# Eight buffers for the ternary units, four projections placed in the weight loads, and later early sums

**Profiler page.** The page is one execution under the profiler, slowest core; times in us unless marked ns, Lnnn a source line. Parts: engine busy times, 40 slices in busy tenths (PEclk is TensorE's granted clock), DMA queues, the critical chain, the costliest instruction groups (busy, mean ns, idle before and its releaser), DMA issues.

```text
span 1991.6 us, 40301 instructions; the slowest of 8 cores (1959.9 to 1991.6 us)
## 1 busy us (share of the span) xinstructions
PE 1876.2 (94%) x14818; PEld 1031.2 (52%) x14882; DVE 1208.6 (61%) x1836; ACT 945.1 (47%) x1261; POOL 385.4 (19%) x476
## 2 busy tenths in 40 slices
PE   4799999999998978999999999999999999999997
PEld 4577776766666633444444444444444444444443
DVE  0366665776876757976556556556556556556553
ACT  1466666566665633335335344434444444344340
POOL 2011121332221136401111111112112112111110
PEclk9899999999998989999999999999999999999999
DMA  9978897677776634264463573663653654644636
GB/s 143 221 247 274 257 276 211 181 239 224 218 192 191 202 91 127 48 158 108 136 151 103 150 148 87 168 135 88 163 136 93 159 131 108 162 119 116 148 87 178
DMA packets 260193, 317.38 MB, mean 159 GB/s; under 512 B 176928, under 2 KB 201632, under 8 KB 255904
## 3 DMA queue, kind: packets, MB, share of 16 engines
q1 hardware_dynamic: 210720, 193.14, 37.2%
q0 software_dynamic: 49280, 121.65, 23.6%
HBM read 251.82 MB, written 37.75 MB: 145 GB/s over the span
## 4 chain that ended last, share of the span: by engine, by line
PE 85%; DMA 7%; DVE 3%; issue 2%; ACT 1%; POOL 1%; another core or an unknown queue 0%; SPq 0%; DVEq 0%; POOLq 0%; ACTq 0%
PE pb L793 24%; PE pb L885 15%; PE pb L609 11%; PE pS L793 7%; PE pb L622 4%; PE pb L723 4%; PE pb L733 3%; PE pD L885 3%; PE pS L885 3%; PE pD L793 2%; DMA wk_sb<-wk 2%; DMA p0in<-wu 1%; PE pb L656 1%; PE pb L852 1%; DMA p0in<-wd 1%
## 5 line engine op out<-in xcount | busy, mean ns | idle before, releaser
L885 PE MATMUL pb<-ring,hqT 128*128 128x512 fp8e4 x1408 | 390.9, 379 | 0.0
L542 POOL TENSOR_TENSOR ht<-ht,hq 128x512 f32<-128x512 f32 x112 | 141.7, 1265 | 476.5 <-ACT hq L1448 476.5
L793 PE MATMUL pb<-wgs,xA 128*128 128x512 fp8e4 x896 | 230.0, 379 | 0.0
L885 PEld LDWEIGHTS pb<-ring,hqT 128*128 128x128 f16 x1408 | 137.7, 98 | 166.9 <-issue 3.1
L1469 ACT ACTIVATE ht<-ht,cons,qm 128x1024 f32<-128x1024 f32 x128 | 148.6, 1231 | 95.4 <-DVE qm L1165 88.9
L1110 DVE TENSOR_TENSOR ht<-pb,ht 128x512 f32<-128x512 f32 x128 | 88.4, 691 | 149.0 <-ACT ht L1429 98.8
L609 PE MATMUL pb<-xTb,wq_sb 128*128 128x128 bf16 x2048 | 131.9, 230 | 46.2 <-DMA wq_sb<-wq 23.2
L793 PE MATMUL pb<-wus,xS 128*128 128x512 fp8e4 x672 | 172.5, 379 | 0.0
L1429 ACT ACTIVATE ht<-pb,cons,xsc 128x512 f32<-128x512 f32 x128 | 99.4, 777 | 144.4 <-PE pb L793 103.3
L1173 DVE TENSOR_SCALAR hq<-ht 128x1024 f16<-128x1024 f32 x128 | 87.3, 693 | 123.0 <-DMA hqT<-hq 89.6
L1145 DVE TENSOR_REDUCE amp<-ht 128x1 f32<-128x1024 f32 x128 | 154.9, 1210 | 1.8
(11 more groups left out here) (151 smaller groups left out, 3084.4 us busy)
## 6 DMA issues: line engine op xcount, KB each, us to landing
ring<-w_hbm SPq DMA_DIRECT2D x128, 512.0 KB, 4.3
x_c<-x SPq DMA_DIRECT2D x32, 512.0 KB, 7.7
s_hbm<-x_c SPq DMA_DIRECT2D x32, 512.0 KB, 6.1
p0in<-wd POOLq DMA_DIRECT2D x32, 512.0 KB, 6.4
p0in<-wg POOLq DMA_DIRECT2D x32, 512.0 KB, 6.6
p0in<-wu POOLq DMA_DIRECT2D x32, 512.0 KB, 6.7
s1x<-s_hbm SPq DMA_DIRECT2D x32, 512.0 KB, 3.7
r2t<-s_hbm SPq DMA_DIRECT2D x32, 512.0 KB, 5.5
```

Of the source, the lines that this page charges most:

```text
L542: eng.tensor_tensor(hsl, hsl, gsc[p % 2], ALU.mult).then_inc(p_m1, 1)
L793: mm = eng.matmul(bank[:], xo[:, x0 + ic * 128:x0 + (ic + 1) * 128], wsb[:, w0 + ic * step:w0 + ic * step + 512], start=first and ic == 0, ...
L885: mm = eng.matmul(bk[r][:], hqT[k][:, kt * 128:(kt + 1) * 128], ring[l % 4][:, wo_:wo_ + 512], start=(kt == 0), stop=(kt == 31))
```

**Starting point.**

- time, median of 3: 1983.36 us (1982.15 to 1983.75)
- profiled execution, its own time: 1993.09 us
- span of its slowest core (core 0): 1991.6 us
- spans of the 8 cores: 1959.9 to 1991.6 us
- busy: TensorE (PE): 1876.2 us, 94%
- busy: VectorE (DVE): 1208.6 us, 61%
- busy: ScalarE (ACT): 945.1 us, 47%
- busy: GpSimd (POOL): 385.4 us, 19%
- chain that ended last: TensorE 85%, DMA 7%, VectorE 3%, issue 2%

**Computes.**

```python
def attention(x, W_q, W_k, W_v, W_o):          # H=16 heads of 64, per sequence
    q, k, v = x @ W_q, x @ W_k, x @ W_v
    def step(carry, qkv):
        S_K, C_QV, G = carry
        q_t, k_t, v_t = qkv
        G = G + k_t[:, None] * (k_t @ C_QV)[None, :]
        S_K = S_K + k_t[:, None] * k_t[None, :]
        C_QV = C_QV + q_t[:, None] * v_t[None, :]
        return (S_K, C_QV, G), q_t @ (S_K @ C_QV - G)
    return scan(step, zeros, (q, k, v)) @ W_o

def weight_quant(w):                            # ternary weights
    scale = 1.0 / clip(mean(abs(w)), 1e-05)
    return clip(round(w * scale), -1, 1) / scale
def act_quant(x):                               # 8 bits per row
    scale = 127.0 / clip(max(abs(x), axis=-1), 1e-05)
    return clip(round(x * scale), -128, 127) / scale
def bitlinear(x, w):
    return act_quant(x) @ weight_quant(w)

x = layernorm(x + attention(x))                 # x: (8, 4096, 1024)
h = silu(bitlinear(x, w_gate)) * bitlinear(x, w_up)     # 1024 -> 4096
x = layernorm(x + bitlinear(h, w_down))                 # 4096 -> 1024
```

**Change tried.**

- Ternary units are loaded into eight buffers: the four of before, and four parts of wus and wgs that are not written yet; from unit 72 on only the four of before are used. The quantised w_down units have eight places, in wgs, where before they had four of their own. GpSimd waits for unit u - 1, stores it if it belongs to w_down, and issues the load of the next unit of that buffer.
- Every second unit is quantised on ScalarE (48 of 96), where it was every third (32 of 96).
- Q of chunks 0 to 3 is projected in step -2, K of chunk 0 in step -2 and K of chunks 1 to 3 in step -1; steps 0 and 1 project no Q and K. Q of chunk 3 and K of chunks 2 and 3 lie in parts of wus. The second load of transposed x comes before those of Wk, where it came between the two halves of Wv.
- In steps up to 2 the first sum of ScalarE comes at the step's end, where it came ahead of the copies of K.

```diff
@@ -75,12 +75,17 @@
 def on_act(u):
-    return u % 3 == 2
+    return u % 2 == 1
 def q_chunks(i):
-    return [0, 1] if i == -2 else [] if i == -1 else [i + 2] if i + 2 < NC else []
+    return [0, 1, 2, 3] if i == -2 else [i + 2] if 2 <= i < NC - 2 else []
+
+
+def k_chunks(i):
+
+    return [0] if i == -2 else [1, 2, 3] if i == -1 else [i + 2] if 2 <= i < NC - 2 else []
 def bank_table():
@@ -99,7 +104,8 @@
         for c in q_chunks(i):
             use("Q", c, 2)
         use("B", i + 1, 4)
-        use("K", i + 2, 2)
+        for c in k_chunks(i):
+            use("K", c, 2)
         if i >= NC - 2:
             use("G", 2 * (i - NC + 2), 1)
             use("P", 2 * (i - NC + 2), 1)
@@ -157,7 +163,7 @@
         d_wq, d_wk, d_wv, d_wo = sems("d_wq", 2), sems("d_wk", 2), sems("d_wv", 2), sems("d_wo", 2)
         d_xT = sems("d_xT", 2)
         d_x, d_s1 = sems("d_x", 3), sems("d_s1", 3)
-        d_p0, d_w8 = sems("d_p0_", NP0), sems("d_w8_", 4)
+        d_p0, d_w8 = sems("d_p0_", 2 * NP0), sems("d_w8_", 8)
         d_ps = sems("d_ps", NPS)
         d_s1l, d_xop = sem("d_s1l"), sems("d_xop", 2)
         d_ring, d_r2, d_y = sems("d_ring", 4), sems("d_r2_", 2), sems("d_y", 2)
@@ -223,7 +229,7 @@
         wo_sb = E1(nc.sbuf_tensor("wo_sb", [128, 8 * D], BF16))
         p0in = [E1(nc.sbuf_tensor(f"p0in{i}", [128, D], F32)) for i in range(NP0)]
         p0lo = E1(nc.sbuf_tensor("p0lo", [128, D], BF16))
-        p0w8 = [E1(nc.sbuf_tensor(f"p0w8_{i}", [128, D], FP8)) for i in range(4)]
+        p0acc = E1(nc.sbuf_tensor("p0acc", [128, 48], F32))
         p0sum = E1(nc.sbuf_tensor("p0sum", [128, 3], F32))
         x_c = [E1(nc.sbuf_tensor(f"x_c{i}", [C, D], F32)) for i in range(3)]
         xTb = [E1(nc.sbuf_tensor(f"xTb{i}", [128, 2 * D], BF16)) for i in range(2)]
@@ -268,10 +274,16 @@
         gsc = [hq[i].ap().bitcast(F32) for i in range(2)]
-        p0acc = p0w8[3].ap().bitcast(F32)[:, 0:48]
         ones = p0lo.ap().bitcast(F32)[:, 0:128]
+        q_c = [qT[c % 3] for c in range(NC)]
+        k_c = [kT[c % 2] for c in range(NC)]
+        q_c[3], k_c[2], k_c[3] = (wus.ap().bitcast(BF16)[:, 8192 + 1024 * b:9216 + 1024 * b]
+                                  for b in range(3))
         psum_in = [t.ap().bitcast(F32)[:, k * 2048:(k + 1) * 2048]
                    for t in (wgs, wus) for k in range(4)][:NPS]
+        p0ins = [t[:] for t in p0in] + [t.ap().bitcast(F32)[:, o:o + D] for t in (wus, wgs)
+                                        for o in (6144, 7168)]
+        p0w8 = [wgs[:, 16384 + b * D:16384 + (b + 1) * D] for b in range(8)]
         NSQ = sum(on_act(u) for u in range(96))
         def sum_done(k):
@@ -283,19 +295,42 @@
             return ((s_w8 if on_act(u) else v_w8),
                     sum(on_act(u) == on_act(m) for m in range(u + 1)))
+        def p0_buf(u):
+
+            return u % (2 * NP0) if u < 72 else u % NP0
+
+        def p0_uses(u):
+
+            return sum(p0_buf(m) == p0_buf(u) for m in range(u + 1))
+
+        def p0_next(u):
+
+            return [m for m in range(u + 1, 96) if p0_buf(m) == p0_buf(u)][:1]
+
         def w8_buf(u):
-            return (2 if on_act(u) else 0) + (unit_done(u)[1] - 1) % 2
+            return (4 if on_act(u) else 0) + (unit_done(u)[1] - 1) % 4
         def w8_uses(u):
-            return (unit_done(u)[1] + 1) // 2
+            return (unit_done(u)[1] + 3) // 4
+
+        def w8_room(e, u):
+
+            if u < 32:
+                e.wait_ge(d_w8[w8_buf(u)], 16 * (w8_uses(u) - 1))
+            if u >= 64:
+                for m in range(32):
+                    e.wait_ge(d_w8[w8_buf(m)], 16 * w8_uses(m))
+            if u >= 80:
+                for m in (69, 70, 71):
+                    e.wait_ge(*unit_done(m))
         def w8_out(u):
             wi, b, ss = unit_of(u)
             if wi == 2:
-                return p0w8[w8_buf(u)][:]
+                return p0w8[w8_buf(u)]
             return (wgs, wus)[wi][:, (ss * 8 + b) * D:(ss * 8 + b + 1) * D]
@@ -308,8 +343,7 @@
             for i in range(3):
                 e.wait_ge(d_s1[i], 16 * ((32 - i + 2) // 3))
             for u in range(32):
-                if u + 6 >= 32:
-                    e.wait_ge(d_w8[w8_buf(u)], 16 * w8_uses(u))
+                e.wait_ge(d_w8[w8_buf(u)], 16 * w8_uses(u))
         UNITS_OF_PIECE = [[unit_done(32 + 16 * (p // 2) + k) for k in (13, 14, 15)]
                           for p in range(8)]
@@ -473,29 +507,30 @@
                               in_=sum_block(W3, k)).then_inc(d_ps[k % NPS], 16)
             def unit_load(u):
-                if u >= 96:
-                    return
+                if u in (6, 7):
+                    e.wait_ge(*sum_done(45))
                 wi, b, ss = unit_of(u)
-                if u >= NP0:
-                    done = u - NP0
-                    ws, wn = unit_done(done)
-                    e.wait_ge(ws, wn)
-                    if done < 32:
-                        eng.dma_start(out=w8_hbm[:, done * D:(done + 1) * D],
-                                      in_=p0w8[w8_buf(done)][:]
-                                      ).then_inc(d_w8[w8_buf(done)], 16)
-                eng.dma_start(out=p0in[u % NP0][:],
+                eng.dma_start(out=p0ins[p0_buf(u)],
                               in_=W3[wi][b * 128:(b + 1) * 128, ss * D:(ss + 1) * D]
-                              ).then_inc(d_p0[u % NP0], 16)
+                              ).then_inc(d_p0[p0_buf(u)], 16)
+
+            def unit_out(u):
+                e.wait_ge(*unit_done(u))
+                if u < 32:
+                    eng.dma_start(out=w8_hbm[:, u * D:(u + 1) * D], in_=p0w8[w8_buf(u)]
+                                  ).then_inc(d_w8[w8_buf(u)], 16)
+                for m in p0_next(u):
+                    unit_load(m)
             def pump(i):
                 for k in sums_at(i):
                     sum_load(k + NPS - 1)
                 if i == 13:
-                    for u in range(NP0 - 1):
+                    for u in range(2 * NP0):
                         unit_load(u)
                 for u in quants_at(i):
-                    unit_load(u + NP0 - 1)
+                    if u > 0:
+                        unit_out(u - 1)
             def rsqrt(c):
@@ -543,10 +578,9 @@
             xT_load(0)
             w_load(d_wq, wq_sb, wq_d)
+            xT_load(1)
             w_load(d_wk, wk_sb, wk_d)
-            w_load(d_wv, wv_sb, wv_d, (0,))
-            xT_load(1)
-            w_load(d_wv, wv_sb, wv_d, (1,))
+            w_load(d_wv, wv_sb, wv_d)
             for i in range(-2, NC + 1):
                 if i % 2 == 1 and (i + 3) // 2 < 16 and i > 0:
                     xT_load((i + 3) // 2)
...
@@ -688,7 +722,7 @@
                     e.wait_ge(s_D, 2 * c)
                     for pp in range(4):
                         sl = slice((4 * r + pp) * 128, (4 * r + pp + 1) * 128)
-                        eng.matmul(b[:, pp * 128:(pp + 1) * 128], db[:, sl], qT[c % 3][:, sl],
+                        eng.matmul(b[:, pp * 128:(pp + 1) * 128], db[:, sl], q_c[c][:, sl],
                                    start=(pp == 0), stop=(pp == 3), skip_group_check=True)
                     e.wait_ge(v_U, 4 * c + 2 * r + 2)
                     e.wait_ge(s_V, 2 * c + 2)
@@ -909,9 +943,9 @@
                 if nxt:
                     e.wait_ge(s_Q, 2 * i + 4)
                     e.wait_ge(s_K, 2 * i + 4)
-                    scores("B", i + 1, kT[(i + 1) % 2], t_B, v_B)
-                if far:
-                    proj_T("K", i + 2, wk_sb, d_wk, t_K, s_K)
+                    scores("B", i + 1, k_c[i + 1], t_B, v_B)
+                for c in k_chunks(i):
+                    proj_T("K", c, wk_sb, d_wk, t_K, s_K)
                 if i >= NC - 2:
                     gate_up_0(0, 2 * (i - NC + 2))
                 if cur:
@@ -983,15 +1017,14 @@
             def unit_q(u):
                 wi = unit_of(u)[0]
                 k = unit_done(u)[1]
-                e.wait_ge(d_p0[u % NP0], 16 * (u // NP0 + 1))
+                e.wait_ge(d_p0[p0_buf(u)], 16 * p0_uses(u))
                 e.wait_ge(v_sc, 5)
                 e.wait_ge(v_w8, k - 1)
-                eng.tensor_scalar(p0lo[:], p0in[u % NP0][:], thr[:, 3 + wi:4 + wi], None,
+                eng.tensor_scalar(p0lo[:], p0ins[p0_buf(u)], thr[:, 3 + wi:4 + wi], None,
                                   ALU.is_lt).then_inc(v_p1, 1)
                 e.wait_ge(v_p1, k)
-                if u < 32:
-                    e.wait_ge(d_w8[w8_buf(u)], 16 * (w8_uses(u) - 1))
-                eng.scalar_tensor_tensor(w8_out(u), p0in[u % NP0][:], thr[:, wi:wi + 1],
+                w8_room(e, u)
+                eng.scalar_tensor_tensor(w8_out(u), p0ins[p0_buf(u)], thr[:, wi:wi + 1],
                                          p0lo[:], ALU.is_gt, ALU.subtract, saturate=False
                                          ).then_inc(v_w8, 1)
...
@@ -1379,14 +1412,13 @@
             def unit_q(u):
                 wi = unit_of(u)[0]
```

(32 more changed lines are left out.)

**After the run.** About level: a run takes 0.41% less time than it did.

The change took the time from 1984.27 us to 1978.33 us (medians of 15 runs each); the ratio is 0.9959, 95% interval 0.9943 to 0.9975. That is about 8 us faster, where 26.5 us were forecast; the forecast range ended at 1972 us.

The account below looks back on a forecast made before the run. TensorE was taken to set the attention phase's pace, but with waits: 11.5 us gained at the start and 15 us in the ternary stretch, 1983.4 - 26.5 = 1957 us, range 1942 to 1972 us.

Parts of the forecast that it names:

- the start: Attention phase's first chunks: Q and K of chunks 2 and 3 go into TensorE's waits for weights; 11.5 us gained.
- the whole ternary part: Chunks from 340 to 690 us: of the Q projection's 23.0 us of waits for banks, 15 us gained.
- The four moved projections, 14.7 us, go into the waits for weights: At the start, Q and K of chunks 2 and 3 fill TensorE's 17.2 us of waits after its first matmul.
- Chunks 0 and 1 then hold 11.9 us of TensorE work each; 3 us lost: Chunks 0 and 1: TensorE's work about equals what VectorE and ScalarE need with early sums, so 3 us lost.
- Eight buffers take nearly all of VectorE's 50 us of waits for loads away; of the Q projection's 23.0 us, 15 us gained: Ternary stretch: deeper buffers end VectorE's unit-load waits, so the residual frees the Q projection's banks sooner; 15 us gained.
- VectorE loses 33 us of units: Ternary stretch: 16 units of about 2.04 us leave VectorE; ScalarE gains 40 us and its copies come later.
- the strongest way to the other side: Ternary stretch: ScalarE delays its Q, K and O copies 2.5 us in 17 chunks, 42 us; 1999 us; slower 0.05.

**Why the prediction was wrong in size.**

The way was right (faster), the size was not: 26.5 us were forecast and about 8 us came. In the mean of the eight cores of the profiled executions the end moved from 1977.2 to 1967.9 us. What each part was worth there: the start -0.8 us up to the output projection of chunk 13, where +11.5 us were counted; the eight buffers +20.7 us from there to the end, where the whole ternary part was counted with 15 us; the split of every second unit -10.6 us, where it was counted as a help. Together that is the 9.3 us by which the end moved. The last two are read from the kernel with the new start and eight buffers but every third unit on ScalarE: against the kernel before, it took 21.1 us less from chunk 13 to 29, 1.3 less from 29 to 31, and 1.7 more from 31 to the first down projection; with every second unit it is 9.1 us more, 1.9 less and 2.8 more, and 0.6 more after that (differences of unrounded times). That chunks 13 to 31 as a whole gave 15.1 us, where 15 us were counted, is luck: 22.4 us came from the buffers and 7.2 us went to the split, which was counted on the other side. **The main cause of the measured outcome is that the eight buffers earned about 21 us, and the split of units took about 10 us of it back; the start, on which nearly half of the forecast rested, gave nothing, since the moved projections earned about 3.4 us and the later early sums cost 4.2 us.** The -0.8 us of the start is no more than zero: three kernels with this start reached chunk 13 at 340.7, 340.8 and 342.2 us. With the buffers and the start but every third unit on ScalarE the ratio was 0.9920 (0.9897 to 0.9943), against 0.9959 (0.9943 to 0.9975) for the whole change; with the start put back and the units as changed it was 0.9959 again, and with the start alone on the kernel before 1.0014 (0.999 to 1.0039).

**"The four moved projections, 14.7 us, go into the waits for weights" (17.2 us): this step failed first.** The waits were added up without asking which of them lie behind the load that the moved work needs. (The sum itself was a little off too: 14.7 us less 3 us is 11.7 us, not 11.5.) The changed kernel's TensorE on core 0 (start, us, what, idle before):

```profile
20.74 3.57 PE L643 MATMUL pb<-xTb,wq_sb 128*128 128x128 bf16 x32 [20.74 <-DMA wq_sb<-wq]
27.18 15.28 PE L643 MATMUL pb<-xTb,wq_sb 128*128 128x128 bf16 x224 [2.87 <-DMA wq_sb<-wq]
42.29 1.95 PE L643 MATMUL pb<-xTb,wk_sb 128*128 128x128 bf16 x32
48.33 3.57 PE L643 MATMUL pb<-xTb,wk_sb 128*128 128x128 bf16 x32 [4.09 <-DMA wk_sb<-wk]
...
54.63 11.81 PE L643 MATMUL pb<-xTb,wk_sb 128*128 128x128 bf16 x192
67.19 3.62 PE L656 MATMUL pb<-wv_sb,xTb 128*128 128x512 bf16 x16
```

The waits of 2.87 and 4.09 us are still there, as before (2.83 and 4.63 us). Only the wait for Wv, 9.8 us on that core, was filled; but Wk now lands at 48.9 us in the mean instead of 41.4, since transposed x was put ahead of it, and three and a half K projections (15.4 us) stand behind it. So the second half of V of chunk 0 began at 68.8 us instead of 62.4: 6.4 us late, with Wv landed at 62.5. Putting Wk ahead again, with transposed x behind it, moved the first output projection by only 0.6 us (83.4 us against 84.0, both with the early sums put back), since Q and K of chunks 2 and 3 then stand behind transposed x, which lands at 48.3 us. It is the work behind the last load before Wv, and not the order of the two loads, that does not fit: it took 19.9 and 18.7 us in these two kernels, about 15 us of it projections of Q and K, against 13 to 14 us of loading. The first 32 matmuls after the wait for Wk took 3.57 us, where 64 take 3.68 us at full clock; the mean granted clock was 0.80 between 45 and 70 us on core 0 of either kernel. From one start to the next it is 107 ns in the first group and 56 ns in the 192 matmuls that follow. The Trainium skill, "TensorE: Matmul & The Clock Gate", section "Wait — 56ns, not 53.3ns?", gives start to start of 106.7 ns at 128 columns with the clock at 1.2 GHz and 55.6 ns at 2.4 GHz; the trace agrees, with 107 ns and 56 ns.

**"Chunks 0 and 1 then hold 11.9 us of TensorE work each; 3 us lost": the loss was sized too low.** Step 0 earned its share: from the second half of V of chunk 0 to the end of V of chunk 1 it took 14.0 us instead of 21.7. But from the first to the second output projection it is 17.5 us against 19.3, 1.8 us earned of 7.4. VectorE there, core 0 of the changed kernel:

```profile
86.78 0.69 DVE L1068 TENSOR_TENSOR x_c<-x_c,pb 128x512 f32<-128x512 f32 x1 [7.67 <-PE pb L757]
88.51 0.69 DVE L1068 TENSOR_TENSOR x_c<-x_c,pb 128x512 f32<-128x512 f32 x1 [1.04 <-PE pb L757]
89.11 2.48 DVE L1060 TENSOR_TENSOR uts<-pb,trium_sb 128x512 bf16<-128x512 f32 x4
91.51 1.27 DVE L1075 BATCH_NORM_STATS2 bn<-x_c 128x6 f32<-128x512 f32 x2
92.89 0.21 DVE L1080 BATCH_NORM_AGGREGATE bnmv<-bn 128x2 f32<-128x12 f32 x1
93.05 2.48 DVE L1060 TENSOR_TENSOR bts<-pb,trium_sb 128x512 bf16<-128x512 f32 x4
```

From the end of the output projection (88.4 us) VectorE has its residual, one set of masks, statistics and the other set of masks in a row, nearly without a gap, until 95.5 us; TensorE needs those last masks for the next chunk. In the mean of the cores it waited 3.4 us for VectorE between these two output projections, where before it did not wait, and was then granted the lower of its two clocks (1.2 GHz) for 3.8 us, which costs 1.9 us more by an estimate from half the speed. The Q and K projections were what used to cover this row. It was taken as a matter of VectorE's share of busy time (11.9 us against what it "needs"), where its latency in a row counts. No run here took a piece out of the row; this reading rests on the trace.

**The later early sums, counted with nothing, cost 4.2 us.** All that was earned by chunk 1 (3.1 us) was lost between the output projections of chunks 3 and 4 (24.9 us against 19.3). ScalarE of the changed kernel, core 0:

```profile
124.69 2.01 ACT L1410 ACTIVATE wgs<-wgs,cons 128x2048 f32<-128x2048 f32 x1
126.60 0.20 ACT L1410 ACTIVATION_READ_ACCUMULATOR wgs<-wgs,cons 128x1 f32 x1
126.69 2.00 ACT L1410 ACTIVATE wus<-wus,cons 128x2048 f32<-128x2048 f32 x1
128.58 0.20 ACT L1410 ACTIVATION_READ_ACCUMULATOR wus<-wus,cons 128x1 f32 x1
128.68 1.20 ACT L1434 CAST qT<-pb 128x512 bf16<-128x512 f32 x2
```

Both sums of step 2 are at its end; before, the first of them stood ahead of the copies of K:

```profile
113.24 2.00 ACT L1377 ACTIVATE wgs<-wgs,cons 128x2048 f32<-128x2048 f32 x1
115.14 0.19 ACT L1377 ACTIVATION_READ_ACCUMULATOR wgs<-wgs,cons 128x1 f32 x1
115.24 0.57 ACT L1402 CAST kT<-pb 128x512 bf16<-128x512 f32 x1
```

GpSimd waits for each sum before it loads the next block, and only then issues the load of transposed x. On core 0 of the changed kernel it had issued three blocks of 1 MB at 127.4, 127.9 and 129.3 us and transposed x at 130.0 us, which landed at 146.1 us, 1.6 us too late; before, blocks went out at 114.3, 115.9 and 119.1 us, one more at 130.1, and transposed x, issued at 130.7 us, landed at 143.9 us. With the early sums alone put back the wait for transposed x, 4.4 us in the mean of the cores, was gone on all of them, and chunk 13 came 4.2 us earlier.

**"Eight buffers take nearly all of VectorE's 50 us of waits for loads away; of the Q projection's 23.0 us, 15 us gained": the mechanism was right, and the buffers' size too low.** With every third unit on ScalarE and eight buffers, chunks 13 to 29 took 314.6 us instead of 335.7, 21.1 us less, and the Q projection's wait for the residual was 2.5 us. Of the distances from one output projection to the next there, over all cores, 83% were within 0.2 us of the 19.26 us of TensorE's own pace, against 39% in the kernel before. The 23.0 us were those of the slowest core, 17.2 us in the mean, so the recorded waits alone don't give 21.1 us: all waits of TensorE in that stretch together fell by 15.8 us (20.4 to 4.6). The rest is a term that the sum put at nothing, the clock: in the mean of the cores TensorE was granted the lower of its two levels for 13.7 us of the stretch before, and for 2.6 us here. As an estimate, half of that time is lost, 6.8 us against 1.3, so 5.5 us gained; with the 15.8 us that makes 21.3 of the 21.1 us. On each core of these two kernels the stretch less its waits and that loss is 306 to 309 us.

**"VectorE loses 33 us of units": near in size (30.0 us measured), wrong as a gain.** With the buffers alone VectorE already waited 33.7 us for TensorE at its residuals, so that work taken off it bought nothing. On ScalarE the 16 more units (34.2 us measured, 40 counted) cost: on the slowest core the K projection waited 4.7 us for its copies of Q, ten times up to 0.6 us, and with the split only 18% of the distances from one output projection to the next are within 0.2 us of 19.26 us, their median being 19.75 us. The Trainium skill, "Perfetto Trace Analysis", section "Tensor Engine Instruction (MATMUL, LD_WEIGHTS)", says that ScalarE, VectorE and GpSimd take their instructions strictly in order; the trace agrees, in the early sums of core 0, with the copy of Q at 128.68 us standing right behind a sum that it does not need. The prediction named ScalarE's later copies as the strongest way to the other side, with 42 us (2.5 us in each of 17 chunks); it came with 9.1 us from chunk 13 to 29. Of these, 7.9 us are longer waits of TensorE (12.5 us against 4.6, in the mean of the cores), 6.5 us of them for ScalarE's copies, 5.2 for those of Q.

**Behind chunk 31, not in the sum at all: 4.6 us.** In step 30 ScalarE has three units instead of two. In the changed kernel its last unit ended 5.4 us ahead of the output projection of chunk 31 in the mean, where before it was 8.3 us. GpSimd waits for that unit, then makes five weight differences (9.85 us) and only then the reciprocal root for chunk 30; the last residual began 12.4 us after that output projection instead of 9.5, and TensorE waited for its banks (6.0 us instead of 3.1). With the last six units split as before the stretch fell from 116.6 to 113.1 us (112.0 in the kernel before; the last 1.1 us was not traced), though the time of the whole kernel didn't show it.

**What to carry to other kernels.**

Before work is moved into waits, mark each wait with the load that the moved work needs: only the waits behind that load count, and a load put earlier for the sake of the moved work pushes back all behind it in the queue. Give an engine that is late because its inputs are late deeper buffers first, and read its waits again before any of its work is given away; here the buffers earned 21 us and the transfer of work on top of them cost 10 us (on four buffers it was not tried). Read the granted clock beside the waits: here 15.8 us of waits went, and some 5.5 us of time lost to the lower clock with them. An operation moved within one engine's order moves what waits for it in the order of another: the sums moved by half a step on ScalarE made GpSimd bunch its loads, and a load that TensorE needed landed late, for 4.2 us.

**What was not expected of the hardware.**

A load of 0.5 MB of transposed x, issued at about 130 us, took 9.4 to 15.9 us from issue to landing on the eight cores of the kernel before (mean 13.2 us), where one block of 1 MB is issued just ahead of it, and 15.6 to 21.8 us (mean 18.9 us) in the changed kernel, where three are; with the early sums put back the mean was 12.5 us. Up to 180 us the loads issued by GpSimd landed in the order in which they were issued, on every core of all eight kernels. So how long a load takes there depends on what the same engine issued just before it.

TensorE's granted clock did not only fall in the waits for weights at the start. Between the output projections of chunks 13 and 29, where the kernel before waited 8 to 12 times on each core for the residual, mostly for 0.2 to 5 us, it was 0.980 of full speed in that kernel and 0.996 once the eight buffers had taken these waits away.
